# A fused MoE, attention and MoE kernel: split products begin with the high parts, finer waits, and another order of the steps

### Which function is being tuned?

```python
x = x + 0.5 * ffn(layernorm(x))
x = x + attention(layernorm(x))
x = x + 0.5 * ffn(layernorm(x))

def ffn(x):                       # 8 experts, top 2 by softmax, and a shared one; hidden size 256
    w = top2_softmax_weights(x @ gate_w)
    y = sum(w[:, e:e + 1] * ((silu(x @ w_gate[e]) * (x @ w_up[e])) @ w_down[e]) for e in range(8))
    return y + (silu(x @ ws_gate) * (x @ ws_up)) @ ws_down

def attention(x):                 # 16 query heads, 4 key heads of 8 features; two halves of 4 features
    q, k, v = rotary(rms(x @ Wq.T)) * gain, rotary(rms(x @ Wk.T)), (x @ Wv.T) * sigmoid(x @ Wg.T)
    a1, a2 = causal(q1, k1, v1), causal(q2, k2, v2)
    return concat([a1 - lam * a2, a1 + lam * a2]) @ Wo.T
```

### Which lines change?

The change has four parts.

1. The products with a fresh transpose (`logits`, the first `gate_proj` of a run, `project`, `out_proj`) do all matmuls that read only the high part first, and wait for the low part after them. The bank's first matmul alone has `start` set.
2. `normed` signals each token tile, and `turn_x` waits for them one by one. `moments` waits for each tile's `stats` by itself, and adds the epsilon, which `power` on GpSimd did before. `collect` waits for its forerunner by token tile.
3. TensorE waits that an earlier wait already covers are dropped in `scores` and `mix`.
4. `plan` takes the order of each engine from a table of places (`TURN`) in the place of priorities (`LEAD`); all engines have another order, and the banks follow from it. Some durations and lags of the table are changed, and `clear_v` waits for `make_blocks`.

```diff
@@ the tables of the order @@
-PATIENCE = 0.049
-
-LEAD = {
-    "add_att": "2344 4414",
...
+
+TURN = {
+    "add_att": "203 242",
...
...
@@ plan @@
         for k, t in ready.items():
             e = engine_of[k]
-            if doing[e] or k[0] in BANKED and not unheld:
+            if turn[k] != len(order[e]) or k[0] in BANKED and not unheld:
                 continue
             t = max(t, free[e], shared_port_free(e, parts[k][0][1]))
             found[e].append((max(t, min(unheld)) if k[0] in BANKED else t, k))
         picks = []
         for e in (V, G, T, S):
             if found[e]:
-                soon = min(t for t, k in found[e]) + PATIENCE
-                picks.append(max((x for x in found[e] if x[0] <= soon), key=lambda x: way[x[1]] + ahead[x[1]] - x[0]))
+                picks.append(found[e][0])
...
@@ power (GpSimd) @@
                 pool.wait_ge(stats_done, l + 1)
-                self_.done(g.tensor_scalar(rstd[:, p], mv[:, p, :, 1], LN_EPS, None, ALU.add))
                 g.tensor_tensor(rstd[:, p], rstd[:, p], minus_half[:], ALU.pow).then_inc(rstd_done, 1)
...
@@ stats, moments, normed (VectorE) @@
                 for j in range(SUB):
-                    ins = v.bn_stats(st[:, p, j, :], x_sb[:, b, j, :])
-                made["stats", l] = self_.mark(ins)
+                    made["stats", l, j] = self_.mark(v.bn_stats(st[:, p, j, :], x_sb[:, b, j, :]))
 
             def moments(l):
                 p = l % 2
-                self_.after(made["stats", l])
-                for j in range(SUB):
+                for j in range(SUB):
+                    self_.after(made["stats", l, j])
                     ins = v.bn_aggr(mv[:, p, j, :], st[:, p, j, :])
-                ins.then_inc(stats_done, 1)
+                self_.done(ins)
+                v.tensor_scalar(rstd[:, p], mv[:, p, :, 1], LN_EPS, None, ALU.add).then_inc(stats_done, 1)
 
             def normed(l):
 
@@ -963,9 +953,8 @@
                 if l >= 2:
                     dve.wait_ge(xT_done, l - 1)
                 for j in range(SUB):
-                    ins = v.tensor_scalar(xn[:, p, j, :], x_sb[:, b, j, :], mv[:, p, j, 0:1], rstd[:, p, j:j + 1],
-                                          ALU.subtract, ALU.mult)
-                ins.then_inc(xn_done, 1)
+                    v.tensor_scalar(xn[:, p, j, :], x_sb[:, b, j, :], mv[:, p, j, 0:1], rstd[:, p, j:j + 1],
+                                    ALU.subtract, ALU.mult).then_inc(xn_done, 1)
...
@@ collect (VectorE) @@
                     self_.after(made["weights", f])
-                if n:
+                if n == 1:
                     bank_used(dve, "down_proj", c - 1)
+                elif n:
+                    self_.after(made["collect", c - 1])
                 elif f >= BATCH:
                     bank_used(dve, "out_proj", b)
                 if e == E:
@@ -1084,10 +1075,14 @@
                     return
                 for j in range(SUB):
                     share = w_tok[:, f, j, e:e + 1]
+                    if n > 1 and j == 1:
+                        bank_used(dve, "down_proj", c - 1)
                     ins = v.scalar_tensor_tensor(out=x_sb[:, b, j, :], in0=down_of(c, j), scalar=share,
                                                  in1=x_sb[:, b, j, :], op0=ALU.mult, op1=ALU.add)
                     if c == RUNS * NE - 1 and j == 0:
                         ins.then_inc(tile_done, 1)
+                    elif j == 0:
+                        made["collect", c] = self_.mark(ins)
                 read_bank(ins, "down_proj", c)
...
@@ turn_x, logits, gate_proj (TensorE) @@
             def turn_x(l):
-                pe.wait_ge(xn_done, l + 1)
                 bank_free(pe, "turn_x", l)
                 for j in range(SUB):
+                    pe.wait_ge(xn_done, SUB * l + j + 1)
                     ins = t_.transpose(ps_of("turn_x", l)[:, j * P:(j + 1) * P], xn[:, l % 2, j, :], ident)
                 ins.then_inc(xT_done, 1)
 
@@ -1277,25 +1272,34 @@
                 l = f if f < BATCH else BATCH + f
                 pe.wait_ge(gw_lo_done, 1)
                 pe.wait_ge(xhi_done, l + 1)
+                bank_free(pe, "logits", f)
+                for j in range(SUB):
+                    o = 2 * E * j
+                    t_.matmul(ps_of("logits", f)[:, o:o + 2 * E], x_hi[:, l % 2, j * P:(j + 1) * P], gw_two[:],
+                              start=j == 0, stop=False)
                 bank_used(pe, "turn_x", l)
-                bank_free(pe, "logits", f)
-                for j in range(SUB):
-                    q = slice(j * P, (j + 1) * P)
+                for j in range(SUB):
                     o = 2 * E * j
-                    t_.matmul(ps_of("logits", f)[:, o:o + 2 * E], x_hi[:, l % 2, q], gw_two[:], start=True, stop=False)
-                    ins = t_.matmul(ps_of("logits", f)[:, o:o + E], x_lo[:, l % 2, q], gw_hi, start=False, stop=True)
+                    ins = t_.matmul(ps_of("logits", f)[:, o:o + E], x_lo[:, l % 2, j * P:(j + 1) * P], gw_hi,
+                                    start=False, stop=j == SUB - 1)
                 ins.then_inc(logits_done, 1)
 
             def gate_proj(c):
                 f, b, n, e = halves(c)
+                l = f if f < BATCH else BATCH + f
                 if n == 0:
-                    bank_used(pe, "turn_x", f if f < BATCH else BATCH + f)
+                    pe.wait_ge(xhi_done, l + 1)
                 if f == 0:
                     pe.wait_ge(w_lo_done, n + 2 if n else 1)
                 bank_free(pe, "gate_proj", c)
-                for h in range(2):
-                    k = slice(h * P, (h + 1) * P)
-                    ins = product(ps_of("gate_proj", c)[:, h * SEQ:(h + 1) * SEQ], w_hi[:, e, 0, k], w_lo[:, e, 0, k], x_hi[:, b, :], x_lo[:, b, :])
+                side = [(ps_of("gate_proj", c)[:, h * SEQ:(h + 1) * SEQ], slice(h * P, (h + 1) * P)) for h in range(2)]
+                for h, (o, k) in enumerate(side):
+                    t_.matmul(o, w_hi[:, e, 0, k], x_hi[:, b, :], start=h == 0, stop=False)
+                    t_.matmul(o, w_lo[:, e, 0, k], x_hi[:, b, :], start=False, stop=False)
+                if n == 0:
+                    bank_used(pe, "turn_x", l)
+                for h, (o, k) in enumerate(side):
+                    ins = t_.matmul(o, w_hi[:, e, 0, k], x_lo[:, b, :], start=False, stop=h == 1)
                 ins.then_inc(g_done, 1)
...
@@ project @@
             def project(b):
                 l = BATCH + b
                 pe.wait_ge(wa_lo_done, 1)
+                pe.wait_ge(xhi_done, l + 1)
+                bank_free(pe, "project", b)
+                tile = [(ps_of("project", b)[:, j * QKV:(j + 1) * QKV], slice(j * P, (j + 1) * P)) for j in range(SUB)]
+                for j, (o, q) in enumerate(tile):
+                    t_.matmul(o, x_hi[:, l % 2, q], wa_hi[:, 0:QKV], start=j == 0, stop=False)
+                    t_.matmul(o, x_hi[:, l % 2, q], wa_lo[:, 0:QKV], start=False, stop=False)
                 bank_used(pe, "turn_x", l)
-                bank_free(pe, "project", b)
-                for j in range(SUB):
-                    q = slice(j * P, (j + 1) * P)
-                    ins = product(ps_of("project", b)[:, j * QKV:(j + 1) * QKV], x_hi[:, l % 2, q], x_lo[:, l % 2, q],
-                                  wa_hi[:, 0:QKV], wa_lo[:, 0:QKV])
+                for j, (o, q) in enumerate(tile):
+                    ins = t_.matmul(o, x_lo[:, l % 2, q], wa_hi[:, 0:QKV], start=False, stop=j == SUB - 1)
                 ins.then_inc(proj_done, 1)
...
@@ scores @@
-                bank_used(pe, "turn_q", b, hp)
-                bank_used(pe, "turn_k", b, half)
-                if c in S_OPEN:
+                if c == 0:
+                    bank_used(pe, "turn_q", b, hp)
+                    if hp % 2 == 0:
+                        bank_used(pe, "turn_k", b, half)
+                if c == S_OPEN[0] and hp % 2 == 0:
                     pe.wait_ge(k_opened, 2 * b + half + 1)
                 bank_free(pe, "scores", b, u)
...
@@ mix @@
                 half = hp // 2
-                bank_used(pe, "turn_m", b, hp)
+                if j == 0:
+                    bank_used(pe, "turn_m", b, hp)
                 bank_free(pe, "mix", b, u)
                 o, q = ps_of("mix", b, u), q1[:, b, hp].rearrange("p (t n) i q -> p t i n q", t=SUB)
                 if j < KVH:
-                    pe.wait_ge(k_opened, 2 * b + half + 1)
...
@@ out_proj @@
             def out_proj(b):
                 pe.wait_ge(yahi_done, b + 1)
+                bank_free(pe, "out_proj", b)
+                tile = [(ps_of("out_proj", b)[:, j * P:(j + 1) * P], slice(j * P, (j + 1) * P)) for j in range(SUB)]
+                for j, (o, q) in enumerate(tile):
+                    t_.matmul(o, ya_hi[:, q], wa_hi[:, QKV:], start=j == 0, stop=False)
+                    t_.matmul(o, ya_hi[:, q], wa_lo[:, QKV:], start=False, stop=False)
                 bank_used(pe, "turn_ya", b)
```

(43 more changed lines are left out.)

### Where does the old version spend its time?

How to read it: one execution, slowest core, us unless ns; L and a number is a source line. 1 busy time by engine, 2 the same in 40 slices (tenths; PEclk the granted TensorE clock), 3 DMA queues, 4 the chain that set the end, 5 groups by cost and what they waited for, 6 DMA issues and landing times.

```text
span 146.4 us, 3360 instructions; the slowest of 8 cores (146.2 to 146.8 us)
## 1 busy us (share of the span) xinstructions
PE 138.0 (94%) x1146; PEld 122.6 (84%) x1146; DVE 117.1 (80%) x383; ACT 81.2 (55%) x160; POOL 27.4 (19%) x101
## 2 busy tenths in 40 slices
PE   5898999999999997797998999999999999999992
PEld 4598999999999986566667686666999999999991
DVE  1558999887989999999919998619997895698373
ACT  4349990415603646888999998986242354210400
POOL 3785691002440000536000000200000200000000
PEclk9999999999999999999999999999999999999999
DMA  3799800000000000000000000000000000100001
GB/s 70 182 277 303 261 8 2 0 4 0 0 4 2 2 0 0 0 4 0 0 4 0 0 2 4 0 0 4 0 0 0 7 0 0 40 2 0 0 0 36
DMA packets 4144, 4.48 MB, mean 31 GB/s; under 512 B 544, under 2 KB 3104, under 8 KB 4128
## 3 DMA queue, kind: packets, MB, share of 16 engines
q1 hardware_dynamic: 4128, 4.27, 10.3%
HBM read 4.01 MB, written 0.26 MB: 29 GB/s over the span
## 4 chain that ended last, share of the span: by engine, by line
PE 82%; DVE 5%; DMA 4%; ACT 3%; SPq 2%; issue 1%; DVEq 0%
PE bank L1321 20%; PE bank L1265 12%; PE bank L1267 11%; PE bank L1266 11%; PE bank L1420 5%; DMA w_raw<-in_experts_dram 4%; DVE mx L1173 3%; PE bank L1403 3%; PE bank L1407 3%; PE bank L1423 2%; PE bank L1390 2%; PE bank L1404 2%; PE bank L1358 2%; PE bank L1382 2%; ACT probs L877 1%
## 5 line engine op out<-in xcount | busy, mean ns | idle before, releaser
L1265 PE MATMUL bank<-x_hi,w_hi 128*128 128x256 f32 x144 | 41.9, 291 | 0.4 <-DVE x_lo L972 0.4
L1267 PE MATMUL bank<-x_lo,w_hi 128*128 128x256 f32 x144 | 40.3, 280 | 0.0
L1266 PE MATMUL bank<-x_hi,w_lo 128*128 128x256 f32 x144 | 40.2, 279 | 0.0
L1321 PE MATMUL bank<-w_raw,hid 128*128 128x128 f32 x288 | 35.4, 276 | 0.5 <-DVE hid L1068 0.5
L1321 PEld LDWEIGHTS bank<-w_raw,hid 128*128 128x128 f32 x288 | 33.7, 192 | 0.7 <-DVE hid L1068 0.6
L824 ACT ACTIVATE act_g<-bank 128x512 f32<-128x512 f32 x27 | 16.1, 601 | 27.8 <-PE bank L1267 27.1
L1265 PEld LDWEIGHTS bank<-x_hi,w_hi 128*128 128x128 f32 x144 | 27.2, 189 | 1.3 <-DVE x_lo L972 0.8
L1173 DVE TENSOR_REDUCE mx<-bank 128x4 f32<-128x512 f32 (+1 forms) x40 | 25.6, 678 | 3.2 <-PE bank L1382 3.1
L1266 PEld LDWEIGHTS bank<-x_hi,w_lo 128*128 128x128 f32 x144 | 27.2, 189 | 0.0
L1267 PEld LDWEIGHTS bank<-x_lo,w_hi 128*128 128x128 f32 x144 | 27.2, 189 | 0.0
L1068 DVE TENSOR_TENSOR hid<-act_g,bank 128x512 f32<-128x512 f32 x36 | 24.1, 680 | 2.8 <-PE bank L1267 1.3
(11 more groups left out here) (155 smaller groups left out, 214.1 us busy)
## 6 DMA issues: line engine op xcount, KB each, us to landing
w_raw<-in_experts_dram SPq DMA_DIRECT2D x8, 256.0 KB, 6.7
w_raw<-in_experts_dram SPq DMA_DIRECT2D x11, 128.0 KB, 6.4
x_sb<-in_x_dram SPq DMA_DIRECT2D x2, 128.0 KB, 3.6
wa_raw<-in_att_w_dram SPq DMA_DIRECT2D x1, 176.0 KB, 6.4
out_dram<-x_sb SPq DMA_DIRECT2D x1, 128.0 KB, 3.4
out_dram<-x_sb SPq DMA_DIRECT2D x2, 64.0 KB, 1.6
small<-in_small_dram SPq DMA_DIRECT2D x1, 28.0 KB, 3.8
```

The source lines that it names most:

```text
L1265: t_.matmul(o, a_hi, m_hi, start=start, stop=False)
L1266: t_.matmul(o, a_lo, m_hi, start=False, stop=False)
L1267: return t_.matmul(o, a_hi, m_lo, start=False, stop=stop)
L1321: ins = t_.matmul(down_of(c, j), hid[:, c % 4, tokens], w_raw[:, e, 2, h * P:(h + 1) * P], start=h == 0, stop=h == 1)
```

### How long did it take before?

| | |
|---|---|
| time, median of 3 | 148.9 us (148.86 to 148.9) |
| the profiled execution's own time | 148.95 us |
| its spans, 8 cores | 146.2 to 146.8 us |
| granted TensorE clock, all cores | 1.0 |
| TensorE busy (page of the profile) | 138.0 us, 94% |
| VectorE busy | 117.1 us, 80% |
| ScalarE busy | 81.2 us, 55% |
| GpSimd busy | 27.4 us, 19% |
| chain that ended last, TensorE's share | 82% |
| chain, VectorE's, the DMA's and ScalarE's shares | 5%, 4%, 3% |

### What did the forecast say?

The prediction took TensorE to bound the kernel nearly everywhere, with VectorE feeding it too slowly from 50 to 70 us. Its terms summed as 148.9 - 0.4 - 0.2 - 0.5 = 147.8 us, range 146.6 to 149.2 us.

### Faster or slower?

Change in run time: -2.4%.

The changed kernel takes 145.33 us (median of 4, 145.16 to 145.63) where the kernel before takes 148.88 us on the same chip. The ratio is 0.9764, 95% interval 0.9742 to 0.9787, so 3.55 us are gone.

A forecast was written before the change was run, and what follows sets the result against it.

The forecast's parts named there:

- TensorE bounds the kernel, and its idle time from 50 to 70 us, 2.75 us, is what can be won: Where the first attention begins, VectorE is nearly full and feeds TensorE too slowly, leaving 2.75 us of TensorE idle.
- four waits of 2.8 us in all: TensorE's waits of 0.8, 0.7, 0.7 and 0.6 us for score maxima, a copied q and a hidden tile.
- High parts of a product first, 0.4 us: At four runs and two projections, the low part leaves the way to a product; one such piece counted, 0.4 us.
- Waits by token tile and the moved epsilon, 0.2 us: VectorE's own chain shortens a little where it is full, against one extra small epsilon instruction; 0.2 us for both.
- The order brings back a fifth of the idle time, 0.5 us: Better placed maxima and collects win back a sixth to a fifth of TensorE's 2.75 us idle from 50 to 70 us: 0.5 us.
- TensorE's dropped waits, nothing: The TensorE waits dropped belong to semaphores that came long before, so nothing was counted for them.
- The other side, three new waits from an order that is too tight: Late arrivals stall TensorE's fixed list: three waits of 0.7 us less 1.1 us gained, 149.9 us; chance of slower 0.21.

### Why was the prediction wrong?

The change has 3.55 us of gain (148.88 to 145.33 us, ratio 0.9764); I forecast 1.1 us, with 146.6 us as the lowest end. The main cause of the measured outcome is a pair that I had priced as two separate small terms: the new order of the steps, and the wait of `collect` (the addition of an expert's weighted output to the residual) by token tile. The new order with all old instructions took 148.65 us, and all new instructions in the old order took 148.85 us, by their ratios each some 0.3 us under the kernel before. The new order with the new `collect` alone took 146.87 us and, by the ratio of 0.9838, was 2.4 us below before.

- **TensorE bounds the kernel, and its idle time from 50 to 70 us, 2.75 us, is what can be won: right in the place, too small as a bound.** The same 1146 matmuls are busy for 137.4 us after and 138.0 us before, and the idle time there fell from 2.75 to 0.98 us. But the time from the first matmul's start to the last one's fell by 4.05 us, and only 2.45 us of it are gaps without any matmul. The other 1.6 us lie in the distances between matmuls whose records overlap, and the busy share counts these as busy. I also backed the 2.75 us with four waits of 2.8 us in all, and one of them, 0.6 us for a hidden tile, is at 20 us and not in that stretch.
- **High parts of a product first, 0.4 us: right in mechanism, half the size.** With the old sequence put back the new kernel took 146.21 us, 0.88 us more. I had counted one place in the chain, and had not named the output projections at all. There are two places: the projection of the second attention (0.46 us) and the output projection of the first (0.21 us). At the first of them the product had started 0.73 us earlier behind its forerunner, more than the 0.41 us that the low part takes on VectorE: VectorE was at two score maxima when the high part was ready, so the low part came 0.73 us after it. A busy engine's queue belongs to the price.
- **Waits by token tile and the moved epsilon, 0.2 us: the step that failed most.** With `collect`'s wait alone put back the new kernel took 147.40 us, 2.07 us more. With the norm's waits and the epsilon put back as well it took 147.46 us. So the wait of `collect` was the term, and I had given it no price of its own; the norm's waits are worth 0.2 to 0.3 us by the traces and nothing that the times tell. When a collect waits for the instruction right ahead of it on its own engine, it starts 0.475 us after it; when it waits for the one before that, 0.26 us after it (medians of all cores).
- **The order brings back a fifth of the idle time, 0.5 us: wrong, since it isn't a term by itself.** With the new order the score maxima start 4.3 us earlier, a hole of 3.1 us in VectorE's work at 73 to 77 us is filled, and between 50 and 90 us TensorE turns from 0.4 us behind the kernel before to 3.8 us ahead of it, counted by matmuls. I had looked only at the stretch where VectorE was full, and not at the one behind it, where it was idle. But the new order also puts six collects in a row in two places: right ahead of the first attention's norm at 27 us, where TensorE needs the transpose at 33 us, and at the very end. With the old wait each row takes 4.32 us, with the new one 3.5 us. In the new kernel the old wait costs TensorE 1.04 us of later starts and the end 0.83 us. Together with the 0.8 to 0.9 us of the low part that takes away most of what the order gains.
- **TensorE's dropped waits, nothing: right as far as can be told.** With them put back the kernel took 145.53 us, and the new kernel's own runs lie between 145.16 and 145.63 us.
- **The other side, three new waits from an order that is too tight: it is what the order does with the old instructions.** There TensorE waits 1.3 us for two norms and 0.8 us for a low part. I gave it as a danger of the whole change; the changed instructions are just what takes these waits away.

That the same saving is worth nothing elsewhere was seen too: in the old order there is also a row of six collects, at 24 us, and the new wait shortens it from 4.32 to 3.19 us. With all new instructions in that order the kernel still took 148.85 us, for VectorE then only waited 0.52 us for its next input.

What stays open: the effects of single steps of the order weren't tested. That the earlier score maxima are what closes the gaps from 50 to 90 us is read from the two traces, and no run isolates it. The new `collect` was not run by itself in the old order (only with all other new instructions), and no run put back the norm's waits alone.

### What carries over to other kernels?

An order that was searched with a table of durations goes with the waits that it was searched for: test order and waits together and apart, for here each alone gave 0.2% and both together 2.4%. When an accumulation on one engine is a chain of short instructions, let each wait for the one before the last, by giving it independent tiles in turn, and look whether the chain ends where another engine waits. Look for the idle hole of an engine behind the stretch where it is full: work that can be pulled forward from there is what an order can win. And don't take the idle time of an engine with overlapping records for all that can be won: here it was 2.45 us of 4.05 us.

### What did the runs show of the hardware?

On VectorE a `SCALAR_TENSOR_TENSOR` of 128x128 started 0.26 us after its forerunner when it waited on an instruction two back, and 0.475 us after it when it waited on the forerunner itself; its record is 0.34 us long in both. With no wait of its own it started after 0.267 us. So a semaphore wait on the engine's own last instruction cost 0.21 us, and one on the instruction before that nothing; with five of the first kind six collects took 4.32 us. The Trainium skill, page "VectorE: DVE Perf Modes", section "The DRAIN you can't avoid", says of a chain of eight copies that "the semaphore costs nothing extra here". In this kernel's chain the measurement differs, and it decides: the number of instructions is the same, and only the place of the wait moved.

The some 150 satisfied waits that were taken from TensorE's queue were worth 0.2 us by the medians. That is 0.0013 us each, and not told from nothing.
